# Largest magnitude of an expert matrix: from a GpSimd all-reduce to TensorE, and a new place for one GpSimd pass

### Which function is being tuned?

```python
x = layernorm(x + self_attention(x))                 # 16 heads of 16, causal, gated queries
x = layernorm(x + cross_attention(x, ctx, mask))     # 16 heads of 16
g = softmax(h @ Wr)                                  # h = x, E = 8 experts
top2_w, top2_idx = top_k(g, 2)
hid = relu(einsum('bsh,ehf->bsef', h, W1))           # W1: 8 x 256 x 1024
expert_out = einsum('bsef,efh->bseh', hid, W2)       # W2: 8 x 1024 x 256
x = layernorm(x + sum of the two chosen experts, weighted)
```

### Which lines change?

The all-reduce on GpSimd goes. In its place TensorE transposes the column `largest` (128 x 1) to a row in PSUM at step 19, VectorE reduces the row to one number, TensorE multiplies it with a row of ones at step 20, which writes it to all partitions of a PSUM column, and VectorE makes the scale from that column. The PSUM bank used is that of the cross stream in the first half and of the self stream in the second; waits (`scale_read`) keep later users of the bank behind the reading of the column. In GpSimd's program the first matrix's low part of an iteration now stands behind the split of the next batch's queries instead of ahead of it; the second matrix's low part keeps its place at the start of the next iteration.

```diff
+TURN = H + LAG - 2
+SPREAD = H + LAG - 1
...
 # GpSimd
-        def largest_of_all(e, m):
-            wait(pool, largest_ready, 2 * e + m + 1)
-            wait(pool, scale_chain, 3 * (2 * e + m))
-            pool.partition_all_reduce(largest_all[:], largest[:], P, PMAX).then_inc(largest_all_ready, 1)
-
...
                 pool.tensor_copy(A.res[:], A.src[:]).then_inc(A.res_copied, 1)
-                largest_of_all(i, 0)
-                low_part(i, 0)
             if has(i, 1):
                 split_q(A, i + 1)
+            if has(i, 0):
+                low_part(i, 0)
             if has(i, -1):
 
                 wait(pool, A.ln_done, i)
                 wait(pool, C.res_done, i - 1)
                 pool.tensor_tensor(C.res[:], A.out[:], C.bo[:].unsqueeze(1).to_broadcast((P, TT, D)), ALU.add)\
                     .then_inc(C.res_copied, 1)
-            if has(i, 0):
-                largest_of_all(i, 1)
             if has(i, -2):
...
 # TensorE
+        def scale_read(n):
+            pe.wait_ge(scale_chain, 3 * n + 1)
+
...
         def values(T, b, before, count):
             wait(pe, before, count)
+            if T.cross and has(b, 1):
+                scale_read(2 * (b + 1))
...
             wait(pe, pv_evac, 2 * T.order(b) + half + 1)
+            if half == 0 and not T.cross:
+                scale_read(2 * b + 1)
+            if half == 0 and T.cross and has(b, 2):
+                scale_read(2 * (b + 2))
...
+        def spread_largest(T, n, s, before, count):
+
+            if s == TURN:
+                wait(pe, largest_ready, n + 1)
+                wait(pe, before, count)
+                pe.transpose(T.pp[0:1, 0:P], largest[:], identf[:]).then_inc(largest_turned, 1)
+            if s == SPREAD:
+                wait(pe, biggest_ready, n + 1)
+                pe.matmul(T.pp[:, P:P + 1], ones_row[:], biggest[:], start=True, stop=True).then_inc(biggest_spread, 1)
...
 # end of each step of the first half
+                if has(i, 0):
+                    if has(i, -1):
+                        spread_largest(C, 2 * i, s, C.q_evac, i)
+                    else:
+                        spread_largest(C, 2 * i, s, C.q_evac, 0)
...
 # end of each step of the second half
+                if has(i, 0):
+                    if has(i, 1):
+                        spread_largest(A, 2 * i + 1, s, A.k_evac, i + 2)
+                    else:
+                        spread_largest(A, 2 * i + 1, s, A.nm_evac, i + 1)
...
 # VectorE
-        def measure(e, m, s):
+        def measure(e, m, s, T):
 
             n = 2 * e + m
             if s == H:
                 wait(dve, stage_in, 16 * (n + 1))
-                wait(dve, largest_all_ready, n)
+                wait(dve, largest_turned, n)
                 dve.tensor_reduce(largest[:], stage[:], X, ALU.max, apply_absolute_value=True)\
                    .then_inc(largest_ready, 1)
-            if s == H + LAG - 1:
-                wait(dve, largest_all_ready, n + 1)
+            if s == TURN:
+                wait(dve, largest_turned, n + 1)
+                wait(dve, biggest_spread, n)
+                dve.tensor_reduce(biggest[:], T.pp[0:1, 0:P], X, ALU.max).then_inc(biggest_ready, 1)
+            if s == SPREAD:
+                wait(dve, biggest_spread, n + 1)
                 wait(dve, scaled, n)
                 c = Steps(dve, scale_chain, 3, n)
-                c.link(dve.tensor_scalar(power[:], largest_all[:], LEAST, None, ALU.max))
+                c.link(dve.tensor_scalar(power[:], T.pp[:, P:P + 1], LEAST, None, ALU.max))
```

More of the change, by code:

```diff
@@ L12 @@
 X = mybir.AxisListType.X
-PMAX = bass.bass_isa.ReduceOp.max
 P = 128
@@ L289, in attention @@
     largest = sb("largest", [P, 1], F32)
-    largest_all = sb("largest_all", [P, 1], F32)
+    biggest = sb("biggest", [1, 1], F32)
+    ones_row = sb("ones_row", [1, P], F32)
     power = sb("power", [P, 1], F32)
@@ L347, in attention @@
     largest_ready = sem("largest_ready")
-    largest_all_ready = sem("largest_all_ready")
+    largest_turned = sem("largest_turned")
+    biggest_ready = sem("biggest_ready")
+    biggest_spread = sem("biggest_spread")
     scale_chain = sem("scale_chain")
@@ L509, in _ @@
         setup.link(pool.memset(all_ones[:], 1.0))
+        setup.link(pool.memset(ones_row[:], 1.0))
         setup.link(pool.affine_select(out=upper[:], in_=all_ones[:], compare_op=ALU.is_gt, fill=0.0, base=0,
@@ L728, in transpose_context @@
             wait(pe, C.nm_evac, b)
+            if b == 0:
+                scale_read(0)
             if has(b, -2):
@@ L1250, in iteration @@
                 if has(i, 0):
-                    measure(i, 0, s)
+                    measure(i, 0, s, C)
                 if has(i, -1):
@@ L1281, in iteration @@
                 if has(i, 0):
-                    measure(i, 1, s)
+                    measure(i, 1, s, A)
                 if has(i, 1):
```

### What did one profiled run look like?

The page is one execution under the profiler, slowest core; times in us unless marked ns, Lnnn a source line. Parts: engine busy times, 40 slices in busy tenths (PEclk is TensorE's granted clock), DMA queues, the critical chain, the costliest instruction groups (busy, mean ns, idle before and its releaser), DMA issues. The chain is left out here.

```text
span 977.7 us, 15474 instructions
## 1 busy us (share of the span) xinstructions
PE 705.5 (72%) x5820; PEld 534.7 (55%) x5820; DVE 553.5 (57%) x1282; ACT 336.3 (34%) x603; POOL 188.5 (19%) x169
## 2 busy tenths in 40 slices
PE   3365487776786776776876856650999999999930
PEld 2243365554454554554554533330898998899830
DVE  7233667676676676676675662625443444344455
ACT  2033145543553553453453543230221222112212
POOL 5031032322321311311312230101000000000272
PEclk8577779998998998998898987785999999999975
DMA  4825975575475565656656433005666666666643
GB/s 134 189 75 94 180 142 123 84 160 139 87 148 131 99 136 136 120 110 149 127 90 146 121 60 72 25 21 185 236 258 226 222 258 247 245 220 252 233 139 127
DMA packets 80482, 145.29 MB, mean 149 GB/s; under 512 B 7928, under 2 KB 67224, under 8 KB 72472
## 3 DMA queue, kind: packets, MB, share of 16 engines
q1 hardware_dynamic: 58280, 96.32, 40.4%
q10 hardware_dynamic: 19056, 39.59, 12.4%
q0 software_dynamic: 3072, 8.39, 2.8%
HBM read 83.31 MB, written 33.30 MB: 119 GB/s over the span
## 5 line engine op out<-in xcount | busy, mean ns | idle before, releaser
L883 ACT ACTIVATE p<-ps 128x384 f32<-128x384 f32 (+1 forms) x256 | 131.1, 542 | 132.9 <-PE ps L655 49.2
L1526 ACT ACTIVATE hid<-ph 128x512 f16<-128x512 f32 x92 | 54.9, 597 | 213.3 <-PE ph L1486 213.3
L1486 PE MATMUL ph<-xTt,w 128*128 128x256 f16 x1104 | 125.8, 274 | 0.0
L1498 PE MATMUL py<-w,hid 128*128 128x256 f16 x1104 | 124.1, 273 | 0.0
L1067 DVE TENSOR_REDUCE cross_mx<-pm 128x2 f32<-128x512 f32 x128 | 84.5, 685 | 58.8 <-PE pm L621 58.7
L1486 PEld LDWEIGHTS ph<-xTt,w 128*128 128x128 f16 x1104 | 108.9, 99 | 13.0
L1498 PEld LDWEIGHTS py<-w,hid 128*128 128x128 f16 x1104 | 108.0, 98 | 12.5
L1070 DVE TENSOR_REDUCE self_mx<-pm 128x3 f32<-128x384 f32 x128 | 67.9, 552 | 65.9 <-PE pm L626 65.1
L1595 DVE SCALAR_TENSOR_TENSOR hid<-ph,hid 128x512 f16<-128x512 f32 x92 | 63.6, 692 | 53.5 <-ACT hid L1526 53.5
L545 POOL TENSOR_TENSOR parts<-stage,parts 128x2048 f16<-128x2048 f32 x16 | 65.0, 4061 | 122.0 <-ACT parts L948 64.7
L625 PE MATMUL pm<-self_ks,self_qs 96*128 96x128 bf16 (+1 forms) x256 | 54.1, 268 | 43.4 <-DMA self_ks<-self_kp 16.3
(11 more groups left out here) (245 smaller groups left out, 1196.5 us busy)
## 6 DMA issues: line engine op xcount, KB each, us to landing
w<-expert_parts SPq DMA_DIRECT2D x46, 1024.0 KB, 6.2
stage<-w ACTq DMA_DIRECT2D x16, 1024.0 KB, 9.3
expert_parts<-parts ACTq DMA_DIRECT2D x16, 1024.0 KB, 5.6
self_qs<-self_qp SPq DMA_DIRECT2D x48, 128.0 KB, 8.2
self_ks<-self_kp SPq DMA_DIRECT2D x48, 128.0 KB, 8.3
cross_ks<-cross_kp SPq DMA_DIRECT2D x48, 128.0 KB, 5.1
cross_qs<-cross_qp SPq DMA_DIRECT2D x48, 128.0 KB, 4.7
xin<-sorted_x SPq DMA_DIRECT2D x23, 256.0 KB, 6.1
```

The source lines that it names most:

```text
L883: act.activation(p[:, h % (2 * FOUR), 0:n], ps[:, h % 2, 0:n], ACT.Exp).then_inc(exp_done, 1)
L1486: last = pe.matmul(o, w1[:, u, a, k, f * P:(f + 1) * P], xT[:, u, b, k], start=(n == k == 0), stop=(n == len(PRODUCTS) - 1 and k == KT - 1))
L1498: last = pe.matmul(py[:, u, t * D:(t + 1) * D], hid[:, u, a, f, t * P:(t + 1) * P], w2[:, u, b, f], start=(f == n == 0), stop=(f == FT - 1 ...
L1526: act.activation(hid[:, u, 0, 2 * f:2 * f + 2], ph[:, f].rearrange("p (f t) -> p f t", f=2), ACT.Relu)\
```

### How fast was the old version?

| | before |
|---|---|
| device time, median of 3 runs | 983.41 us (980.41 to 990.02) |
| device time of the profiled execution | 979.42 us |
| its span in the trace | 977.7 us |
| mean granted TensorE clock | 0.868 of full |
| busy: TensorE, VectorE, ScalarE, GpSimd | 72%, 57%, 34%, 19% |
| GpSimd all-reduce | 16 times, 6.1 us in all |
| GpSimd low part | 16 times, 65.0 us in all |
| VectorE `largest` reduction | 16 times, 2.28 us each |

### Faster or slower?

About level: a run takes 0.33% more time than it did.

| | before | after |
|---|---|---|
| device time, median of 20 runs each | 986.07 us (980.41 to 992.76) | 989.14 us (984.86 to 993.04) |
| ratio to before | | 1.0033, 95% interval 1.0018 to 1.0049 |
| device time of the profiled execution | 979.42 us | 992.02 us |
| its span | 977.7 us | 990.3 us |
| mean granted TensorE clock | 0.868 | 0.854 |

The change makes the kernel slower by a third of a per cent, about 3 us. The two profiled executions stand further apart, 12.6 us; they show where time went, and the 20 runs say how much of it is typical.

A forecast was written before the change was run, and what follows sets the result against it. Three coupled in-order engines were taken to bound the kernel, ScalarE waiting for GpSimd's low part. Minus 39 us (pause), plus 17 (later low part) and plus 3 (chain) were summed to minus 19: 965 us, between 950 and 1004.

The forecast's parts named there:

- The pause of 7 us ahead of the low part: GpSimd between last scatter and low part: goes with the all-reduce, about 6.5 us in each of six halves, minus 39 us.
- The strongest objection: On GpSimd behind the scatter: the pause belongs to the scatter too and stays; only costs left, plus 20 us, about 1003 us.
- back to plain element work: GpSimd after the all-reduce: the pause, 7.13 or 7.47 us, read as its return from the all-reduce's code.
- The chain over TensorE adds 3 us: Transpose, reduce, matmul replace the 0.38 us all-reduce and add some 0.4 us to TensorE once a batch: plus 3 us.
- The low part ends 6.6 us later: GpSimd, low part behind the queries' split: ends near 269.7 instead of 263.1; ScalarE's later restart costs plus 17 us.
- The two delays: Low part ending near 269.7 instead of 263.1 on GpSimd, and ScalarE's exponentials restarting about 2.5 us later, seven times.

The follow-up runs named there:

- the reorder alone: The kernel before, its all-reduce kept, with only the first matrix's low part moved behind the queries' split on GpSimd: 1067.24 us, ratio 1.0844.

### Why was the prediction wrong?

The prediction was 965 us (950 to 1004), and faster by over 1% with a chance of 0.58. Measured were 989.14 us against 986.07, ratio 1.0033 (1.0018 to 1.0049): inside the range, on the other side. The main cause: GpSimd's low part, put behind the queries' split, costs as much as the vanished all-reduce gives. With that one pass put back ahead of the split, and the chain over TensorE kept, the kernel took 945.44 us, ratio 0.9593 to before: the new place costs 43.7 us, and the all-reduce, run again in that kernel, costs 41.9.

- "The pause of 7 us ahead of the low part is GpSimd's way back from the all-reduce's code to plain element work; if it goes, six halves gain 6.5 us each, minus 39 us." Right that the all-reduce brings it, and right in size. Last scatter and low part stand 0.18 us apart instead of 7.13. In the kernel of 945.44 us the five stretches that hold a scatter and the pause are 6.5 us shorter each than before, and a sixth, at the end of attention, 3.6 us; a part of that may come from a higher granted clock (0.90 to 0.95 in these halves against 0.86 to 0.87), which was not separated. The all-reduce run again into an unused tile beside the new chain brought the pause (7.05 us) and 41.9 us back, 987.38 against 945.44 us. The strongest objection, that the pause belongs to the scatter, is refuted by the same two kernels: four scatters ahead of the low part cause no pause without an all-reduce. What happens in the pause is not shown; "back to plain element work" is too wide, as with the reorder alone a cast ran at once behind an all-reduce and only the `tensor_tensor` after it paused. The Trainium skill, page "GPSIMD Engine Reference", section 2.1 "Instruction dispatch", says that the first call to a freshly loaded kernel of that engine costs about 6 us more and that no instruction in the profile shows it. The pauses here, 6.8 to 7.7 us in nearly all cases and also without an instruction of their own, are near that in size; that code is loaded in them no run here shows.
- "The chain over TensorE adds 3 us." With chain and all-reduce both, the kernel ran 1.0021 (0.9992 to 1.005) of the kernel before, -0.8 to +4.9 us. The 3 us are neither confirmed nor refuted, and weigh little.
- "The low part ends 6.6 us later, ScalarE restarts about 2.5 us later, seven times: plus 17 us." This is the step that failed: the reorder measured 43.7 us (989.14 against 945.44). The two delays themselves came as forecast. Attention runs in alternating stretches, first halves and second halves of 28 to 40 us each; the second ones, but for the last, hold the queries' split. In the second half looked at (from 258.66 us, before from 249.27), the low part ended 20.4 us after the half's start, as forecast, and the exponential that had stood at 268.83 us came 2.8 us later in its half. Wrong was that nothing else hangs on it. The seven second halves take 243.3 us against 218.7 with the low part first, the six first halves 211.4 against 200.2, and the time ahead of them 7.1 us more. Three things were missed:
  - The next load starts behind the store, and the store behind the low part. In that half ScalarE issued the load 4.4 us later than before, at 279.48 us, right beside the keys' transfers (279.63), and it took 17.2 us to land instead of 10.9. VectorE waited 3.22 us for the data; such waits sum to 25.4 us against 7.4 before, 15.2 of them in the first iteration. With that matrix in its own buffer and loaded early the kernel took 974.9 us: 14 us of the 44.
  - VectorE's subtraction of the keys' parts takes 4.43 us beside the low part, 1.52 us before and 0.69 us alone, and TensorE stands 3.46 us for it. The prediction counted only ScalarE's wait, here 5.00 us. With the early load kept and the store moved four steps on, so that ScalarE no longer waited, the time did not move (974.89 us); with VectorE's subtraction moved three steps on as well it fell to 965.58 us. The two holds together are worth 9 us. The Trainium skill, page "SBUF — State Buffer", section "Who interferes with whom", says that a VectorE instruction with two SBUF inputs contends with a GpSimd instruction that reads SBUF, over a shared port that works as an exclusive lock. The rows agree: the subtraction begins 0.36 us after the low part and ends 0.55 us after it.
  - TensorE's clock. Behind the 3.46 us of idle time in that half it was granted little more than half (0.57 from 281 to 285 us, between its two levels of 1.2 and 2.4 GHz), and eight products took 3.40 us instead of the 1.99 of the kernel before. There are five such stalls: behind four of them the eight products took 3.40 to 3.72 us, and these halves grew by 3.7 to 5.8 us over the kernel before; behind the fifth the clock stayed at full, the products took 1.99 us, and the half grew by 2.9. So a stall can cost more than its length. How much of the loss is clock alone was not separated; as an upper estimate, length times missing clock, summed over the second halves, is 39 us against 28 in the kernel with the low part first, 11 us more.
- What stays open: after the load, ScalarE's wait and VectorE's hold are taken away the kernel is still 20 us behind the one with the low part first (965.58 against 945.44). Its second halves are 17.7 us longer in all (236.4 against 218.7), and their missing clock, summed in the same way, is 43 us against 28, an upper estimate of 15 us for what the clock takes. So most of the rest can be clock. In one such half a stretch of 7 us ran at 0.51 with TensorE busy throughout, after four short waits for VectorE, 3.2 us in 6.5; what brings such a stretch about was not found.
- The profiled pair lies 12.6 us apart, of which 3.6 us are behind the last evacuation of row maxima, where the change moves nothing. That is scatter between executions, not an effect.

### What carries over to other kernels?

A GpSimd all-reduce can cost far more than its record: look at the idle time before the next `tensor_tensor`, and keep the two apart or drop the all-reduce. When a pass on a shared engine moves, follow all that hangs on its end (the store, the load behind it, the buffer) and see what the other engines do in its new place, VectorE above all. And judge each half of such a change alone: here one part gave 42 us and the other took 44.

### What did the runs show of the hardware?

- After an all-reduce GpSimd pauses ahead of its next `tensor_tensor`, 6.8 to 7.7 us in nearly all cases of three kernels and up to 8.4 us. Indirect DMAs and a cast in between start without it, and neither they nor 10 us of idle time use it up; it begins when the `tensor_tensor` is next in line, and a wait of the `tensor_tensor` for its data runs beside it.
- The same VectorE subtraction of 128x512 takes 0.69 us alone and up to 4.43 us beside a GpSimd `tensor_tensor` of 128x2048. Instructions with an input in PSUM were not held: in the kernel before, in the middle of such a pass (259.07 to 263.14 us), a reduction of 128x512 out of PSUM took 0.68 us, and a product with one input in PSUM 0.69 us.
